# Expert tiles of 112 slots in half-array products, and earlier token rows, in a vision tower with mixture of experts

## The edit

The expert tile has CAP = 112 slots in place of 128. The products of `turn_rows`, `hidden` and `down` are issued in pairs, each on one half of the array's columns (64 and 64, in `down` 64 and 48). The integer keys of the first four token tiles and the first scores are computed before the keys of the last tile, and the writing of rows waits for each part apart. w1 and w2 have semaphores of their own. The overflow code stands in one outer branch; OVF goes from 4 to 5. Six warming products on a constant replace four on a cleared buffer.

```diff
-OVF = (T + E * (P - 1)) // P - E
+CAP = 112
+HALVES = ((0, 64), (64, CAP))
+OVF = (T + E * (CAP - 1)) // CAP - E
 RING = 4
 FIRST = D + 2 * P
 EPS = 1e-5
-WARM = 4
+WARM = 6
...
-        blank = nil[:, 0:D].bitcast(BF16)
+        one = nc.const_aps.tensor(1.0, (P, 1), BF16)
...
-            return rows[:, r, :] if r < RING else more[:, r - RING, :]
+            return rows[0:CAP, r, :] if r < RING else more[0:CAP, r - RING, :]
...
+        def weights_of(t):
+            extra = (t - E) // RING + 1 if t >= E else 0
+            return 16 * (t // RING + 1 + extra)
...
-                sp.dma_start(w1s[:, r, :, :], w1[t].rearrange("(k p) f -> p k f", p=P)).then_inc(loaded_w[r], 16)
-                sp.dma_start(w2s[:, r, :, :], w2[t].rearrange("(k p) d -> p k d", p=P)).then_inc(loaded_w[r], 16)
+                sp.dma_start(w1s[:, r, :, :], w1[t].rearrange("(k p) f -> p k f", p=P)).then_inc(loaded_w1[r], 16)
+                sp.dma_start(w2s[:, r, :, :], w2[t].rearrange("(k p) d -> p k d", p=P)).then_inc(loaded_w2[r], 16)
...
-            sp.dma_start(of_expert[0:P, :, :], nil[:, :].unsqueeze(1).to_broadcast([P, E, ROW]))\
+            sp.dma_start(of_expert[0:CAP, :, :], nil[0:CAP, :].unsqueeze(1).to_broadcast([CAP, E, ROW]))\
...
-                sp.dma_start(row_of(t), of_expert[0:P, t, :]).then_inc(gathered[t], 16)
+                sp.dma_start(row_of(t), of_expert[0:CAP, t, :]).then_inc(gathered[t], 16)
...
-            for i in range(OVF):
-                with act.If(n > i):
-                    act.wait_ge(loaded_w[i % RING], 32 * 2 + 64)
-                    gelu(E + i)
+            with act.If(n > 0):
+                for i in range(OVF):
+                    with act.If(n > i):
+                        act.wait_ge(loaded_w1[(E + i) % RING], weights_of(E + i))
+                        gelu(E + i)
...
-            pe.wait_ge(q["blank_ready"], 1)
             for _ in range(WARM):
-                nc.tensor.matmul(ps[:, BZ, :], blank[:, 0:P], blank, start=True, stop=True)
+                nc.tensor.matmul(ps[:, BZ, :], one.to_broadcast([P, P]), one.to_broadcast([P, 2 * D]), start=True, stop=True)
...
-                        m = nc.tensor.matmul(ps[:, BX[t][k], 0:P], hz[:, j, D + k * P:D + (k + 1) * P],
-                                             place32[:, j, t * P:(t + 1) * P],
+                        m = nc.tensor.matmul(ps[:, BX[t][k], 0:CAP], hz[:, j, D + k * P:D + (k + 1) * P],
+                                             place32[:, j, t * CAP:(t + 1) * CAP],
...
-                    m = nc.tensor.transpose(ps[:, 6 + t % 2, k * P:(k + 1) * P],
-                                            row_of(t)[:, D + k * P:D + (k + 1) * P], ident)
+                    for a in range(2):
+                        c = D + k * P + a * ROW_B
+                        m = nc.tensor.matmul(ps[a * ROW_B:(a + 1) * ROW_B, 6 + t % 2, k * CAP:(k + 1) * CAP],
+                                             row_of(t)[:, c:c + ROW_B], ident[0:CAP, 0:CAP], start=True, stop=True)
                 m.then_inc(q["xt_ps"], 1)
...
-                pe.wait_ge(loaded_w[r], 32 * (t // RING + 1) + (32 if t >= E else 0))
+                pe.wait_ge(loaded_w1[r], weights_of(t))
...
                 for f in range(FT):
                     for k in range(KD):
-                        m = nc.tensor.matmul(ps[:, 2 * (t % 2) + f // 4, (f % 4) * P:(f % 4 + 1) * P],
-                                             w1s[:, r, k, f * P:(f + 1) * P], xt[:, t % 2, k, :],
-                                             start=(k == 0), stop=(k == KD - 1))
+                        for a in range(2):
+                            c = f * P + a * ROW_B
+                            m = nc.tensor.matmul(
+                                ps[a * ROW_B:(a + 1) * ROW_B, 2 * (t % 2) + f // 4, (f % 4) * CAP:(f % 4 + 1) * CAP],
+                                w1s[:, r, k, c:c + ROW_B], xt[:, t % 2, k, :], start=(k == 0), stop=(k == KD - 1))
                     if f % 4 == 3:
                         m.then_inc(q["hidden_ps"], 1)
 
             def down(t):
                 r = t % RING
+                pe.wait_ge(loaded_w2[r], weights_of(t))
                 if t >= 2:
                     pe.wait_ge(q["y_ready"], t - 1)
                 for f in range(FT):
                     if t == 1 and f == FT // 2:
                         turn_rows(2)
                     pe.wait_ge(q["gelu_ready"], FT * t + f + 1)
-                    m = nc.tensor.matmul(ps[:, 4 + t % 2, 0:D], gt[:, t % 2, f, :], w2s[:, r, f, :],
-                                         start=(f == 0), stop=(f == FT - 1))
+                    for n0, n1 in HALVES:
+                        m = nc.tensor.matmul(ps[n0:n1, 4 + t % 2, 0:D], gt[:, t % 2, f, n0:n1], w2s[:, r, f, :],
+                                             start=(f == 0), stop=(f == FT - 1))
                 m.then_inc(q["y_ps"], 1)
...
+            def whole_keys(j0, j1):
+                V.tensor_copy(keyu[:, j0:j1], key[:, j0:j1]).then_inc(q["keyu_ready"], 1)
...
             places(2)
+            whole_keys(0, NT - 1)
+            scores_of(0, BY_PE)
             keys(2)
             places(4)
-            V.tensor_copy(keyu[:, :], key[:, :]).then_inc(q["keyu_ready"], 1)
+            whole_keys(NT - 1, NT)
             lowered(4)
             dve.wait_ge(q["count_ps"], 1)
             V.tensor_copy(cnt[:, :], cntp).then_inc(q["count_ready"], 1)
-            scores_of(0, BY_PE)
             for t in range(ONCHIP):
                 dve.wait_ge(q["soon_ps"], KD * (t + 1))
-                V.tensor_copy(xt[:, t, 1, :], ps[:, BX[t][1], 0:P]).then_inc(q["soon1_ready"], 1)
+                V.tensor_copy(xt[:, t, 1, :], ps[:, BX[t][1], 0:CAP]).then_inc(q["soon1_ready"], 1)
             scores_of(BY_PE, NT)
...
-                V.scalar_tensor_tensor(hsum[:, t % 2, :], b2t, score, row_of(t)[:, 0:D],
+                if t >= E:
+                    dve.wait_ge(loaded_w2[t % RING], weights_of(t))
+                V.scalar_tensor_tensor(hsum[0:CAP, t % 2, :], b2t, score, row_of(t)[:, 0:D],
                                        ALU.mult, ALU.add).then_inc(q["hsum_ready"], 1)
                 dve.wait_ge(q["hsum_ready"], t + 1)
                 dve.wait_ge(q["y_ps"], t + 1)
                 if t >= 2:
 
                     dve.wait_ge(scattered[t % 2], 16 * (t // 2))
-                V.scalar_tensor_tensor(yout[:, t % 2, :], ps[:, 4 + t % 2, 0:D], score,
-                                       hsum[:, t % 2, :], ALU.mult, ALU.add).then_inc(q["y_ready"], 1)
+                V.scalar_tensor_tensor(yout[0:CAP, t % 2, :], ps[0:CAP, 4 + t % 2, 0:D], score,
+                                       hsum[0:CAP, t % 2, :], ALU.mult, ALU.add).then_inc(q["y_ready"], 1)
...
             for j in range(NT):
+                if j == NT - 1:
+                    pool.wait_ge(q["keyu_ready"], 2)
                 pool.wait_ge(q["score_ready"], 1 if j < BY_PE else 2)
```

More of the change, by code:

```diff
@@ L99, in constants @@
     put("revval", ((tok < T)[:, :, None] * (E - np.arange(E))[None, None]).reshape(P, -1))
-    put("thr", P * (1 + np.arange(OVF))[None])
+    put("thr", CAP * (1 + np.arange(OVF))[None])
     put("tri", (np.arange(E)[:, None] >= np.arange(E)[None]).reshape(1, -1))
     put("tilenum", np.arange(OVF)[None])
-    put("tilerow", APART + P * (1 + np.arange(OVF))[None])
+    put("tilerow", APART + CAP * (1 + np.arange(OVF))[None])
     put("tok", tok)
@@ L120, in constants @@
     putb("base", np.tile(APART // P * (1 + np.arange(E)), NT)[None])
-    slot = np.arange(ONCHIP * P)
-    iota = (APART * (1 + slot // P) + slot % P).astype(np.float32).reshape(1, ONCHIP * P)
+    slot = np.arange(ONCHIP * CAP)
+    iota = (APART * (1 + slot // CAP) + slot % CAP).astype(np.float32).reshape(1, ONCHIP * CAP)
     return cf, cb.astype(np.dtype("bfloat16")), iota
@@ L151, in vit_tower @@
         ident = C("ident")
-        iota = sb("iota", [P, ONCHIP * P])
+        iota = sb("iota", [P, ONCHIP * CAP])
         pos = sb("pos", [P, NT, D])
@@ L188, in vit_tower @@
         kbd = wide[:, :].rearrange("p (c b h s) -> p c b h s", c=KD, b=B, h=HQ)
-        place32 = wide[:, 0:NT * ONCHIP * P].rearrange("p (j s) -> p j s", j=NT)
+        place32 = wide[:, 0:NT * ONCHIP * CAP].rearrange("p (j s) -> p j s", j=NT)
         probs = sb("probs", [ROWS, 2, CH * GS])
@@ L246, in vit_tower @@
         rows = late(RING * ROW).rearrange("p (r n) -> p r n", r=RING)
-        more = wide[:, NT * ONCHIP * P:NT * ONCHIP * P + (E - RING) * ROW].rearrange("p (r n) -> p r n", r=E - RING)
-        gt = late(2 * FT * P).rearrange("p (b f n) -> p b f n", b=2, f=FT)
-        xt = late(2 * KD * P).rearrange("p (b k n) -> p b k n", b=2, k=KD)
+        more = wide[:, NT * ONCHIP * CAP:NT * ONCHIP * CAP + (E - RING) * ROW].rearrange("p (r n) -> p r n", r=E - RING)
+        gt = late(2 * FT * CAP).rearrange("p (b f n) -> p b f n", b=2, f=FT)
+        xt = late(2 * KD * CAP).rearrange("p (b k n) -> p b k n", b=2, k=KD)
```

(53 more changed lines are left out.)

## The computation

```python
h = h + attn(layernorm(h))                       # 16 heads, causal, in each image
x = layernorm(h).reshape(-1, 256)
logits = (x @ w_red) @ normalised(wg).T          # 8 experts
gates = softmax(logits); idx = argmax(gates); score = gates[idx]
hid = gelu(x @ w1[e] + b1[e])                    # 256 -> 1024, for e = idx
y = hid @ w2[e] + b2[e]                          # 1024 -> 256
h = h + y * score
```

## Baseline

| | |
|---|---|
| median of 3 runs | 134.15 us (133.38 to 134.63) |
| profiled execution, its own time | 133.2 us |
| its span | 131.3 us |
| TensorE busy | 123.5 us (94%) |
| VectorE, ScalarE, GpSimd busy | 56.7, 49.0, 43.0 us |
| granted TensorE clock | 1.00 of full in all slices |
| DMA | 33.37 MB, mean 254 GB/s |

### One profiled run, no edit

The page is one execution under the profiler, slowest core; times in us unless marked ns, Lnnn a source line. Parts: engine busy times, 40 slices in busy tenths (PEclk is TensorE's granted clock), DMA queues, the critical chain, the costliest instruction groups (busy, mean ns, idle before and its releaser), DMA issues.

```text
span 131.3 us, 2724 instructions
## 1 busy us (share of the span) xinstructions
PE 123.5 (94%) x1038; PEld 105.4 (80%) x1038; DVE 56.7 (43%) x177; ACT 49.0 (37%) x145; POOL 43.0 (33%) x58
## 2 busy tenths in 40 slices
PE   5999999999999999999999998999999999999970
PEld 1777887877667777786999986999798999999850
DVE  1231799463986767889866001512102121220210
ACT  0300002383865757555457360066033331506000
POOL 8800033760093095617818500050020202020022
PEclk9999999999999999999999999999999999999999
DMA  4999999259459999999996519999999994000000
GB/s 130 289 353 363 396 409 415 102 163 189 96 125 176 232 368 384 365 381 361 401 361 258 234 51 297 339 406 364 399 364 382 357 387 160 24 0 24 2 28 30
DMA packets 19934, 33.37 MB, mean 254 GB/s; under 512 B 1799, under 2 KB 13704, under 8 KB 19918
## 3 DMA queue, kind: packets, MB, share of 16 engines
q1 hardware_dynamic: 18382, 30.73, 70.2%
q0 software_dynamic: 768, 2.12, 4.3%
q10 hardware_dynamic: 768, 0.31, 0.9%
HBM read 27.75 MB, written 5.84 MB: 256 GB/s over the span
## 4 chain that ended last, share of the span: by engine, by line
PE 59%; DMA 14%; issue 10%; DVE 5%; POOL 4%; SPq 3%; ACT 1%; POOLq 0%
PE ps L535 11%; DMA w2s<-w 9%; PE ps L807 9%; PE ps L821 8%; PE ps L683 5%; PE ps L602 4%; PE ps L696 4%; PE ps L595 4%; PE ps L665 3%; PE ps L727 3%; DMA slot_scratch<-hz,keyu 3%; SPq L356 3%; POOL slot_scratch L1207 2%; DMA early<-embed_in 2%; PE ps L690 2%
## 5 line engine op out<-in xcount | busy, mean ns | idle before, releaser
L518 ACT ACTIVATE early<-ps,b1s 128x128 f32<-128x128 f32 x64 | 18.2, 370 | 33.0 <-PE ps L807 30.1
L807 PEld LDWEIGHTS ps<-early,w1s 128*128 128x128 f32 x256 | 29.3, 192 | 0.9 <-DMA w2s<-w 0.6
L807 PE MATMUL ps<-early,w1s 128*128 128x128 f32 x256 | 29.7, 276 | 0.2 <-DMA w2s<-w 0.2
L821 PE MATMUL ps<-w2s,early 128*128 128x256 f32 x128 | 28.8, 379 | 0.0
L821 PEld LDWEIGHTS ps<-w2s,early 128*128 128x128 f32 x128 | 23.8, 190 | 2.9
L535 PE MATMUL ps<-early 128*128 128x256 f32 x60 | 15.2, 410 | 0.4 <-DMA early<-embed_in 0.2
L535 PEld LDWEIGHTS ps<-early 128*128 128x128 f32 x60 | 12.0, 206 | 3.0 <-DMA early<-embed_in 1.1
L1088 DVE COPY early<-ps 128x256 f32<-128x256 f32 x6 | 2.5, 424 | 27.2 <-PE ps L790 27.2
L1212 POOL DMA_INDIRECT out<-pos,early x4 | 3.9, 975 | 25.2 <-DVE pos L1104 24.9
L1212 POOL DMA_INDIRECT out<-pos,wide x4 | 3.9, 974 | 21.1 <-DVE pos L1104 21.1
L602 PE MATMUL ps<-xnt,wqkv 128*128 128x296 f32 x32 | 9.1, 422 | 0.0
(11 more groups left out here) (141 smaller groups left out, 169.4 us busy)
## 6 DMA issues: line engine op xcount, KB each, us to landing
w1s<-w SPq DMA_DIRECT2D x8, 1024.0 KB, 9.2
w2s<-w SPq DMA_DIRECT2D x8, 1024.0 KB, 11.8
slot_scratch<-nil SPq DMA_DIRECT2D x1, 2560.0 KB, 15.3
early<-embed_in SPq DMA_DIRECT2D x5, 448.0 KB, 7.0
early<-slot_scratch SPq DMA_DIRECT2D x4, 320.0 KB, 4.2
wide<-slot_scratch SPq DMA_DIRECT2D x4, 320.0 KB, 6.0
b2s<-b SPq DMA_DIRECT2D x4, 256.0 KB, 7.7
wqkv<-w_qkv SPq DMA_DIRECT2D x1, 768.0 KB, 11.0
```

The costliest lines, as they stand in the source:

```text
L518: nc.scalar.activation(gt[:, t % 2, f, :], ps[:, 2 * (t % 2) + f // 4, (f % 4) * P:(f % 4 + 1) * P], ACT.Gelu, bias=b1t[:, f:f + 1]).then_ ...
L807: m = nc.tensor.matmul(ps[:, 2 * (t % 2) + f // 4, (f % 4) * P:(f % 4 + 1) * P], w1s[:, r, k, f * P:(f + 1) * P], xt[:, t % 2, k, :], star ...
L821: m = nc.tensor.matmul(ps[:, 4 + t % 2, 0:D], gt[:, t % 2, f, :], w2s[:, r, f, :], start=(f == 0), stop=(f == FT - 1))
```

## Expected

TensorE was taken to bound the kernel from about 68 us to the end. First products (4.0 us), second products (0.1 to 0.3), dispatch, waits and branches summed to about 5.0 us: 134.15 - 5.0 = 129.2 us, range 127.2 to 131.8.

## Measured

New time over old: 0.973, so faster.

| | before | after |
|---|---|---|
| median | 133.76 us (133.35 to 134.63, 4 runs) | 129.86 us (129.22 to 130.33, 4 runs) |
| ratio to before | | 0.973, 95% interval 0.968 to 0.977 |
| profiled execution, its span | 133.2, 131.3 us | 130.33, 128.4 us |
| first expert product starts | 68.28 us | 68.90 us |
| last scatter issued | 128.89 us | 126.15 us |

The account below looks back on a forecast made before the run.

Parts of the forecast that it names:

- what bounds a first product: Expert stage, first products: a pair at 93.3 ns plus up to 5%, 3.0 to 3.13 us per expert, 4.0 us saved.
- first run's rival: 112 slots alone, whole-array products: 32 records at 93.3 ns plus 5 ns, about 128.8 us, ratio 0.963; no chance given.
- expectation of the second run: 128 slots in halves: 106.7 ns a pair plus some 3 ns, 3.5 us per expert, ratio 1.00 to 1.01.
- Halves overlap: First expert products: the halves must overlap to gain anything; a pair expected at 93.3 ns plus up to 5%.
- Second products: Expert stage: they stay at about 3.4 us per expert, 0.1 to 0.3 us saved in all.
- Dispatch: The four last dispatches of 1.0 us shrink by a few per cent, 0.3 us saved.
- Rows written sooner: GpSimd's row writes: 1 to 2 us sooner, they keep ahead of a TensorE that comes sooner to its turned rows.
- waits of 0.4 and 0.2 us: TensorE's waits: 0.4 us at turned rows, which sooner rows keep ahead of; the 0.2 us for w2 goes.
- Branches: End of the kernel, overflow branches: they may give 0.3 us; the last scatter keeps its length.
- 0.08 for slower by over 1%: Whole kernel: chance of slower by over 1% 0.08, within 1% 0.05, faster by over 1% 0.87.

Follow-up runs that it names:

- first run: Changed kernel with 112 slots, its three expert products (turned rows, first, second) on the whole array as before: 132.33 us, ratio 0.993.
- second run: Kernel before with 128 slots, only its three expert products issued in halves of the columns: 138.7 us, ratio 1.039.
- third: Changed kernel, only the turned rows back as whole-array transposes: 130.44 us, ratio 0.978.
- fourth runs: Changed kernel, only the second products back on the whole array, one product for each step: 132.13 us, one run.
- fifth runs: Changed kernel, only TensorE's outer overflow branch removed, one branch for each of five overflow tiles: 138.01 us, ratio 1.034.
- sixth runs: Changed kernel with VectorE's order of before, so the first row is written as late as before: 130.21 us, ratio 0.975.

## Looking back

### Why the prediction had the time right and the cause wrong

The forecast was 129.2 us, in a range of 127.2 to 131.8; measured were 129.86 us, from 133.76 us.

**The main cause** is the first expert product in halves of the array's columns with 112 slots: 3.57 us before and 3.07 us after for one expert, 4.0 us over all eight. It takes both parts of the change. With 112 slots and whole-array products it stayed at 3.56 us and the kernel took 132.33 us (ratio 0.993); with halves and 128 slots it took 3.49 us.

In these traces a product leaves load records (LDWEIGHTS), with the shape of its stationary operand, and as many matmul records, with that of its moving one. In the kernel before, the 128 float32 calls of the first products (16 for each of 8 experts) have 256 of each, two for a call, and the 12 float32 transposes of the turned rows have 12 of each, one for a call.

**The step that failed: what bounds a first product.** The forecast let its time follow the slots: 93.3 ns for 112 columns, in its sum and in the first run's rival, are 0.83 ns a moving column, and the 106.7 ns for 128 in the expectation of the second run are the same rate. No run shows these terms; the runs showed 96.0 ns (112 columns) and 109 ns (128 columns) for a pair in halves, and 216 ns for a record of 256 columns: 0.82 to 0.84 ns for each column more. On the whole array 128 slots took 111.6 ns a record, close to the 109 ns of the stream, but what bound it was the load of 128 stationary columns: load records are 192 ns for 128 columns, 177 ns for 112 (second products of the first run) and 137 ns for 64, 0.86 ns a column from first to last, so an estimate of 110 ns, and 111 ns a record stayed when the moving columns went to 112 on the whole array. The two limits lay about 2% apart in the kernel before, so the rows of its experts fitted both. A group that could have told them apart stood in the same trace: attention's transposes move 101 columns against 111 stationary ones. An estimate of the stream, 96.0 ns less 11 columns at 0.84 ns, is 87 ns, one of the load, 111 at 0.86 ns, is 95 ns, and they ran at 97 ns each:

```profile
41.39 0.58 PE ps L665 x6
L665 PE MATMUL ps<-cf,probs x48: 261/261/341, 34.5 to 56.9; 101*111 101x101 f32 x48
```

Once the product is in halves it is bound by its slots, as forecast: 109 ns a pair with 128, 96.0 ns with 112.

**Halves overlap** (predicted: 93.3 ns a pair plus up to 5%): right. 3.07 us for 32 pairs are 96.0 ns each. Two loads of 64 columns one behind the other would be, by the 0.86 ns a column, 2 x 55 = 110 ns, so by this estimate the loads of the two halves overlap as well. With 128 slots a pair takes 3.49 / 32 = 109 ns, 13 ns more for 16 columns more, 0.82 ns a column: there the stream binds, and halves bring next to nothing (3.49 us for 3.57).

**Second products** (predicted: 0.1 to 0.3 us less; missed): 3.46 us before and after; no run shows the 3.4 us of the forecast. With 256 moving columns, 216 ns a record, the load does not show in the time: it is 3.46 us with 128 stationary columns on the whole array (before), with 112 there (the first run) and with halves of 64 and 48 (after). They are in halves for another reason: with them alone on the whole array, each change of form cost 0.15 to 0.18 us, and the kernel took 132.13 us in its one run.

**Turned rows** (not priced in the prediction): a loss of 0.95 us. Two transposes of one record each, 0.22 us together, became four plain products of two records each, 0.39 us together, in six places. Putting them back alone gained nothing (130.44 us), since the changes of form came to the same.

**Dispatch** (predicted: 0.3 us less; missed): the products that build the first two experts' tiles stayed whole-array products with 128 stationary columns, and took 0.99, 1.13 and 1.00 us with 128 slots, 0.98, 1.12 and 0.98 us with 112; the same error as in the first product.

**Rows written sooner** (predicted: this keeps them ahead of a TensorE that comes sooner to its turned rows; not needed): against TensorE's first expert product the row writes did start 1.6 us sooner than with the old order, but with that order put back alone the kernel took 130.21 us and TensorE had no wait at the turned rows. The waits of 0.4 and 0.2 us did go, in the whole-array kernel with 112 slots too; which of its other parts (280 KB of rows an expert for 320 KB, the separate semaphore for w1) removed which was not tried.

**Branches** (predicted: the outer branch may give 0.3 us; the largest miss in size): with TensorE's five overflow branches apart, and nothing else changed, the kernel took 138.01 us, 3.4% slower than before. The first of the five took 0.36 us and each of the other four 3.1 to 3.3 us, and the span ended 12.0 us after TensorE's last product. In the kernel before, three of four branches took 0.2 to 0.4 us and one 2.6 us; they ended 0.4 us after the last product, hidden behind the last result, scatter and landing, which take about 4 us there. With halves and 128 slots only one of the four stayed short (0.37 us) and three took 3.1 to 3.6 us. The outer branch of the changed kernel, around five tiles, took 3.5 us, about as much as a long branch around one, and was hidden too. So what counts is how many branches are long: one of four before, and with halves, which double the records of the first and second products (256 to 512, 128 to 256), three of four and four of five. The outer branch gains nothing that shows against before (from the last scatter to the end 2.4 us before, 2.3 us after), but without it the sign of the change turns. The forecast, with 0.08 for slower by over 1%, did not count this way to slower. One packet of the instruction queue lies in each of the four branches of 3.1 to 3.3 us and in the one of 2.6 us, and none in the branches of 0.2 to 0.4 us; that a long branch waits for its packet is inferred from this, not shown by a record.

**The gap of 0.5 us** in the first products of the changed kernel (not foreseen): it stands at the same place, behind 68 records, in the kernels whose first products are halves of 112 slots (0.53 us; 0.25 us there and 0.47 us later with the transposes put back), and neither in the whole-array one nor in the one with halves of 128 slots. That it is instruction fetch could be argued from the doubled records, but the halves of 128 slots have as many, and the instruction queue moved nothing from 71.5 to 73.1 us, around the gap at 72.38 us. Its cause stays open.

So 5.0 us was the sum of terms that were partly not there, against 3.9 us measured; 4.0 us came from the first products, and the forecast missed that the load bound them before. That the forecast lay within 0.7 us is in part luck: the change held the halves, which a time that follows the slots alone does not ask for. A kernel with the slots and without the halves, by the same reasoning, would have been forecast at about 129 us and takes 132.33 us.

### What to carry to other kernels

Before a product is made shorter in its moving columns, compare its time for each record with both limits, the stream and the load of its stationary columns (measured here at a granted clock of 1.00: 0.82 to 0.84 ns for each moving column more, 109 ns for 128; 0.86 ns for each stationary column more, an estimate of 110 ns for 128), and look for a group in the trace where the two differ. Halves of the array's columns paid here only where the load had bound (3.57 to 3.07 us; second products 3.46 us in both forms), and then for whole stretches: each change between half and whole products cost about 0.15 us. When an edit multiplies an engine's instructions, read how long each skipped branch over that code takes, and put one branch around all of it: here that was 129.86 us against 138.01 us.

### What the runs showed of the hardware that was not expected

- Pairs of products on two halves of the columns overlap in their loads as well as in their streams: 96.0 ns a pair with 112 moving columns, against estimates of 110 ns for two loads in a row (0.86 ns a column, from the load records) and 189 ns for two streams in a row (216 / 256 ns a column, from the second products on the whole array).
- A change between whole-array and half-array products costs 0.14 to 0.18 us (third and fourth runs), seen in both directions (3.46 to 3.60 and 3.64 us, 3.07 to 3.22 us).
- TensorE's skipped branches come in two kinds: 0.2 to 0.4 us, with no packet on the instruction queue, and 2.6 to 3.8 us, with one. The length hardly follows the code skipped: 3.1 to 3.6 us over one overflow tile in halves (104 matmul records; second and fifth runs), 3.4 to 3.8 us over five (the changed kernel, first, third, fourth and sixth runs).
- Two float32 transposes with 128 stationary columns took 0.19 us on the whole array (first run), 95 ns each at 112 moving columns, less than the 111 ns of products with 128 stationary columns. Their loads are recorded with 140 to 149 ns for 128 columns (before, first and third runs), those of products with 192 ns. Attention's float32 transposes with 111 stationary columns have load records of 177 ns, like a product's with 112, and ran at 97 ns each, near the 95 ns estimated for their load.
